# Constant-tile products in TensorE's first idle stretches of an attention kernel

### What is the reference?

```python
q = layer_norm(jnp.transpose(zt_prev + pos_enc(...)[None], (0, 2, 1)), ln_q_g, ln_q_b)
kv = layer_norm(jnp.transpose(za + pos_enc(...)[None], (0, 2, 1)), ln_kv_g, ln_kv_b)
Q, K, V = split(q @ Wq), split(kv @ Wk), split(kv @ Wv)      # 16 heads of 8
attn = jnp.einsum('bhqd,bhkd->bhqk', Q, K) / math.sqrt(DH)
ctx = jnp.einsum('bhqk,bhkd->bhqd', jax.nn.softmax(attn, axis=-1), V)
...
r = ctx @ Wo + q
out = gelu(layer_norm(r, ...) @ W1 + b1) @ W2 + b2 + r
```

### What was edited?

A helper issues n fp32 products of a constant 128x128 tile (filled with -0.5) with itself into one bank of the output accumulators. Nobody reads them, and the first real product into that bank starts it anew. They stand at TensorE's start (18, as soon as the tile is set), ahead of turn -1 (17), ahead of turn 0 (22) and ahead of each of turn 0's first 12 steps (1 each; LAG is 12).

```diff
+    def idle_products(n):
+
+        for _ in range(n):
+            nc.tensor.matmul(VB[0][:, 0:128], half[:, :], half[:, :], start=True, stop=True)
+
     def tensor(pe, guests):
         def run(p):
+            if p["v"] == -1:
+                idle_products(17)
+            if p["v"] == 0:
+                idle_products(22)
             for s in range(UNITS):
+                if p["v"] == 0 and s < LAG:
+                    idle_products(1)
                 b = p["b"]
...
         @block.tensor
         def _(pe):
+            pe.wait_ge(const_set, 1)
+            phases[0]["idle_products"](18)
             pe.wait_ge(consts_in, env["nconst"])
```

More of the change, by code:

```diff
@@ L426, in clear_rest @@
             nc.vector.memset(VA[k][:, :, :, D0:D0 + 1], 1.0).then_inc(va_set, 1)
-    return {"tensor": tensor, "scalar": scalar, "vector": vector, "gpsimd": gpsimd, "sync": sync, "clear": clear, "tables": tables, "stored": stored}
+    return {"idle_products": idle_products, "tensor": tensor, "scalar": scalar, "vector": vector, "gpsimd": gpsimd, "sync": sync, "clear": clear, "tables": tables, "stored": stored}
 FP = 2
```

### Where does the old version spend its time?

The page is one execution under the profiler, slowest core; times in us unless marked ns, Lnnn a source line. Parts: engine busy times, 40 slices in busy tenths (PEclk is TensorE's granted clock), DMA queues, the critical chain, the costliest instruction groups (busy, mean ns, idle before and its releaser), DMA issues.

```text
span 643.3 us, 11811 instructions
## 1 busy us (share of the span) xinstructions
PE 547.5 (85%) x3936; PEld 295.4 (46%) x3936; DVE 490.3 (76%) x1022; ACT 341.1 (53%) x662; POOL 334.2 (52%) x363
## 2 busy tenths in 40 slices
PE   2388999989998888898798778899999999998976
PEld 1233333333332322233345545566666666665655
DVE  5587888988886879527663276798989898988962
ACT  4113888888886678583242213545454545453324
POOL 3435544566644410213313293968686868786712
PEclk9555999999997889799898868899999999998999
DMA  7855577667657583455711534454545453546300
GB/s 220 249 123 124 159 186 187 159 159 206 204 166 171 128 217 82 143 168 139 192 40 45 88 77 76 91 92 90 91 93 91 92 85 81 91 76 95 70 1 33
DMA packets 97115, 78.47 MB, mean 122 GB/s; under 512 B 11520, under 2 KB 91936, under 8 KB 97056
## 3 DMA queue, kind: packets, MB, share of 16 engines
q1 hardware_dynamic: 92576, 71.44, 48.4%
q10 hardware_dynamic: 4480, 6.29, 3.6%
HBM read 31.30 MB, written 29.36 MB: 94 GB/s over the span
## 4 chain that ended last, share of the span: by engine, by line
PE 44%; DVE 18%; POOL 16%; issue 8%; DMA 5%; ACT 5%; SPq 3%; POOLq 0%; DVEq 0%; ACTq 0%
PE bank L155 7%; PE bank L1055 7%; PE bank L177 7%; POOL xn L352 5%; PE bank L1073 4%; DVE g_S L1473 4%; DVE mx L283 2%; POOL parts L346 2%; POOL g_a L940 2%; PE bank L1083 2%; POOL parts L344 2%; PE bank L196 2%; POOL rstd L328 2%; DVE g_S L1479 2%; PE bank L202 2%
## 5 line engine op out<-in xcount | busy, mean ns | idle before, releaser
L283 DVE TENSOR_REDUCE mx<-bank 128x2 f32<-128x512 f32 x256 | 168.6, 685 | 36.5 <-PE bank L155 31.3
L228 ACT ACTIVATE prob<-bank 128x512 f32<-128x512 f32 x256 | 147.5, 603 | 49.5 <-PE bank L162 46.7
L155 PE MATMUL bank<-KS,QS 48*128 48x256 bf16 x512 | 103.2, 298 | 29.3 <-ACT prob L228 8.9
L162 PE MATMUL bank<-QS,KS 50*128 50x256 bf16 x512 | 101.0, 287 | 0.5 <-ACT prob L228 0.3
L177 PE MATMUL bank<-prob,VA 128*32 128x256 f32 x1024 | 87.0, 414 | 0.4 <-ACT prob L228 0.4
L1473 DVE TENSOR_TENSOR_SCAN g_S<-bank,g_a 128x256 f32<-128x256 f32 x128 | 77.5, 665 | 8.7 <-POOL g_a L940 8.7
L155 PEld LDWEIGHTS bank<-KS,QS 48*128 48x128 bf16 x512 | 30.0, 97 | 112.9 <-DVE mx L283 66.1
L940 POOL TENSOR_TENSOR g_a<-g_vbc,g_k 128x1016 f32<-128x1016 f32 x32 | 75.0, 2344 | 0.0
L344 POOL TENSOR_TENSOR parts<-rest,zero 128x512 bf16<-128x512 f32 x16 | 16.7, 1044 | 103.9 <-DVE rest L309 103.9
L965 POOL TENSOR_TENSOR g_xm<-g_z,g_xa 128x256 f32<-128x256 f32 x80 | 59.0, 765 | 0.0
L1479 DVE TENSOR_TENSOR g_S<-g_S,g_r 128x1024 f32<-128x1024 f32 x32 | 44.3, 1383 | 0.4
(11 more groups left out here) (182 smaller groups left out, 1085.5 us busy)
## 6 DMA issues: line engine op xcount, KB each, us to landing
g_vbc<-g_v SPq DMA_DIRECT2D x128, 128.0 KB, 3.9
raw_scratch<-raw SPq DMA_DIRECT2D x16, 512.0 KB, 3.4
stack_scratch<-parts SPq DMA_DIRECT2D x32, 192.0 KB, 3.0
QS<-stack_scratch SPq DMA_DIRECT2D x32, 192.0 KB, 3.7
KS<-stack_scratch SPq DMA_DIRECT2D x32, 192.0 KB, 4.5
xin<-in_x_ctx ACTq DMA_DIRECT2D x16, 256.0 KB, 3.2
stack_scratch<-parts SPq DMA_DIRECT2D x32, 128.0 KB, 2.8
q_scratch<-qkvT SPq DMA_DIRECT2D x16, 128.0 KB, 3.5
```

What stands on the lines that cost most here:

```text
L155: m = nc.tensor.matmul(SM[s % 2][:, a * T:(a + 1) * T], QS[b.slot][rows, 2 * tp + a, qb * 128:(qb + 1) * 128], KS[b.slot][rows, 2 * tp + a ...
L162: m = nc.tensor.matmul(SC[u % 2][:, a * T:(a + 1) * T], KS[cur.slot][rows, 2 * tp + a, kb * 128:(kb + 1) * 128], QS[cur.slot][rows, 2 * tp ...
L228: nc.scalar.activation(prob[u % NPROB][:, :, :].rearrange("p a t -> p (a t)"), SC[u % 2][:, :], ACT.Exp, scale=1.0 / math.sqrt(D0)).then_i ...
L283: nc.vector.tensor_reduce(mx[:, qb, NTILE * hh + 2 * tp:NTILE * hh + 2 * tp + 2], SM[hh][:, :].rearrange("p (a t) -> p a t", a=2), AX_X, A ...
```

### How fast was the old version?

| | |
|---|---|
| median of 3 runs | 648.8 us (644.01 to 649.57) |
| profiled execution | 645.08 us |
| its span | 643.3 us |
| TensorE products busy | 547.5 us, 85% of the span |
| VectorE busy | 490.3 us, 76% |
| ScalarE busy | 341.1 us, 53% |
| GpSimd busy | 334.2 us, 52% |

### Faster or slower?

The kernel now needs 1.0% more time.

The changed kernel took 655.08 us (median of 19 runs, 648.91 to 661.56), the kernel before 646.14 us (19 runs, 642.57 to 651.85). The ratio is 1.010, with a 95% interval of 1.007 to 1.013: about 6.5 us slower, outside the forecast range.

A forecast was written before the change was run, and what follows sets the result against it. It took the chain through TensorE at low clock in the early turns as the bound; savings of 1.5, 0.5, 1.5, 0.7 and perhaps 1 us were put at 4 to 5 us, giving 643.8 us, range 639.5 to 649.5.

The forecast's parts named there:

- The price of a product: One added fp32 product on TensorE: about 0.28 us at the low clock and 0.16 us at the full one.
- The way to the slower side that the forecast named: Clock stays low or falls again; twelve step products add 3.4 us to a turn TensorE bounds, giving about 652 us.
- the group of 22 fits ahead of the stack: Before turn 0: the 22 products take about 6 us at low clock, before the stack arrives at 30.29 us.
- The clock held through turn 0: First maxima turn at raised clock: 1.5 us saved between transposes and rest; next turn 1.5 us, third 0.7 us.
- Half a microsecond in the opening steps: Opening steps of the first maxima turn: a raised clock saves about 0.5 us.
- About 1 us from the first projections: Very first projections: if the first 18 products raise the clock ahead of them, another 1 us or so saved.

### Why was the prediction wrong?

The forecast was 643.8 us, 4 to 5 us less than the 648.8 us then known for the kernel before, because TensorE would run at its full clock through the first turns. The kernel took 655.08 us against 646.14 us, a ratio of 1.010 (1.007 to 1.013).

**Main cause.** The twelve products placed ahead of turn 0's steps lie on the path that sets the end, and they made the loss. With only them taken out the kernel took 1.000 of the time before (0.997 to 1.003); with only them put in, without the groups ahead of the turns, it took 1.007 (1.003 to 1.012). In the trace of the changed kernel eleven of them fill 5.6 us of the chain that ended last, at 0.42 us each while the clock is high and 0.43 to 0.72 us after its fall; the first ran before the stack was there. Some of that stands in place of time in which TensorE waited for VectorE anyway. Turn 0, from its first scores to turn 1's transposes, grew from 48.89 - 30.29 = 18.6 us to 52.62 - 30.10 = 22.5 us, and the next two turns inherit 3.7 to 3.8 us.

**The price of a product.** It was put at 0.28 us low and 0.16 us high, a quarter of a row of four transposes. That was the wrong row, as four transposes are four matrix instructions: the fp32 product is two matrix instructions with a weight load each (36 instructions for the group of 18), and between bf16 scores it takes 0.72 and 0.42 us. The way to the slower side that the forecast named, 3.4 us from twelve products in a turn bound by TensorE, was the one that happened, and the chain holds 5.6 us of them. That the group of 22 fits ahead of the stack was right: it ended at 27.6 us, 2.5 us before the first scores.

**The clock held through turn 0: it did not.** This was the step of the forecast that carried the gain, and the one that failed first: saving 1.5 us in each of two turns and 0.7 us in a third needed the full clock there. The groups do raise the clock: the first four transposes of the changed kernel take 0.63 us. But at 33 us, five steps into turn 0, it fell to the lower level, with TensorE's records showing it busy without a break since turn 0's first scores at 30.10 us, and stayed there until about 67 us. In all four kernels with the groups the clock was low before 35 us, in one traced execution of each: without step products (31 us), with them (33 us), with the pause of 2.5 us before turn 0 filled by 34 products instead of 22 (34 us), and with three bf16 products per step (31.6 us). So the pause was not needed for the fall, nor were the products in the steps: with the groups alone turn 0's transposes took 1.12 us again, and the turn 18.4 us (30.11 to 48.49) beside 18.6 us. With that the gain that the groups were to bring was gone. The Trainium skill, "TensorE: Matmul & The Clock Gate", section "What's actually happening", says that the default state is throttled and that activity releases it; the traces agree with the release (0.63 us for transposes after the group, about 1.1 us without it). Why steps that the profile shows as busy did not keep the clock up was not settled.

**Half a microsecond in the opening steps: little was there to win.** In the kernel before, the first five reductions of turn 0 stand back to back on VectorE at the low clock already:

```profile
30.93 3.47 DVE L283 TENSOR_REDUCE mx<-bank 128x2 f32<-128x512 f32 x5 [2.65 <-PE bank L155]
```

A faster TensorE can't shorten steps that VectorE sets at 0.69 us each; with the groups alone only the first reduction came sooner, 0.45 us after the first scores instead of 0.66 us. An added product of 0.42 us brings TensorE's step to 0.74 us even at the full clock, so it costs there too.

**About 1 us from the first projections: not won in the changed kernel, and won and given back with the groups alone.** In the changed kernel VectorE took 2.06 us instead of 1.11 us to normalise the first batch (2.11 us with the step products alone, 1.11 us with the groups alone), the clock fell during the first projections (0.97 and 1.06 us, against 0.70 and 0.59 us with the groups alone), and the write of the first stack was issued at 17.79 us, against 17.61 us in the kernel before. With the groups alone, the write of the first stack was issued at 16.47 us instead of 17.61 us, 1.1 us early. The chain of that run shows where it went: GpSimd was still busy with the next batch's deviation (to 14.19 us) when the parts could have started, the write took 3.91 us instead of 3.27 us, and the read 5.55 us instead of 5.34 us. The stack was there 0.2 us earlier (first scores at 30.11 against 30.29 us).

**What stays open.** Turn 0 explains 3.7 to 3.8 us; the measured ratio is worth about 6.5 us (4.5 to 8.4). The profiled spans differ by 6.3 us. Later in the attention the low stretches fall at other places: the changed kernel's granted clock was 0.97 over 140 to 200 us, where the kernel before had 1.00, and over 200 to 210 us it had 1.00 where the kernel before had 0.50. Whether the change makes such stretches more frequent was not tested. The two executions are still 3.6 us apart at the first update of the scan's state, and 6.3 us at the last:

```profile
L1479 DVE TENSOR_TENSOR g_S<-g_S,g_r x32: 1192/1225/2967, 371.7 to 611.3; 128x1024 f32<-128x1024 f32 x32
L1490 DVE TENSOR_TENSOR g_S<-g_S,g_r x32: 1191/1226/3336, 375.3 to 617.6; 128x1024 f32<-128x1024 f32 x32
```

(First line: before; second: changed. Minimum, median and longest in ns, then the first and last start in us.) So the other 2.7 us of this pair arise in the scan: from first to last update it took 242.3 us here and 239.5 to 240.0 us in the profiles of the kernel before and of the four variants. Most of it arises between 398 and 428 us, where the delay of the scan's groups grows from 3.7 to 6.0 us; over 400 to 410 us the granted clock was 0.75, and 1.00 in the kernel before. That the clock makes this part was not tested, and one execution can't say whether it recurs.

The turn-0 delay is not seen in every total, either. Two variants kept products in the steps, and their traces show turn 1's transposes 4.1 us late (34 products ahead of turn 0) and 5.8 us late (three bf16 products a step). Yet their ratios are 0.998 (0.993 to 1.003) and 0.994 (0.986 to 1.002), while the medians of all their runs are 1.5 and 5.2 us longer than those of the kernel before. What their shorter runs did differently no trace shows.

### What carries over to other kernels?

Price filler by the instruction it becomes, in the place where it will stand: an fp32 product of 128x128 cost 0.42 to 0.72 us between bf16 products here, and a free-looking slot was not free: in turn 0's opening steps TensorE waited 0.78 us for VectorE in every second step, and a product in each step needs more than that. The groups of 18, 17 and 22 in stretches where TensorE only waited cost nothing (1.000 of the time before); of the 5.6 us of filler on the chain in turn 0, the turn grew by 3.9 us. And before counting a faster clock as a gain, look at what else sets each step, and check in the trace that the clock is still up where the gain is to be made.

### What was not expected of the hardware?

The granted clock fell while TensorE's records left no pause: 6.00 of 6 us busy in 26 to 32 and in 32 to 38 us with the pause before turn 0 filled, and a fall at 34 us. The column of the granted clock is also no guide at the start of a trace: with the step products alone it shows 1.00 up to 28 us, though the four transposes at 10.49 us took 1.08 us, about the length that they have at 0.50 (1.12 us). Readings of the clock there went by the length of a known instruction. Whether the fall of the clock makes runs spread is not shown: the ten with bf16 products in the steps lay between 639.92 and 660.70 us, but the kernel before, too, ran between 640.27 and 660.41 us in one set of 25.
